# Seven block products for the queries of the first attention, its keys made ahead, its rotation in place

### Which function is being tuned?

```python
H, KV, HD, HID = (32, 8, 128, 512)
q = (x @ wq).reshape(B, T, H, HD).transpose(0, 2, 1, 3)
k = (x @ wk).reshape(B, T, KV, HD).transpose(0, 2, 1, 3)
v = (x @ wv).reshape(B, T, KV, HD).transpose(0, 2, 1, 3)
q = q * cos + _rotate_half(q) * sin
k = k * cos + _rotate_half(k) * sin
scores = jnp.einsum('bhtd,bhsd->bhts', q, repeat(k, 4)) * (1.0 / np.sqrt(HD))
att = jax.nn.softmax(jnp.where(causal, scores, -inf), axis=-1)
out = jnp.einsum('bhts,bhsd->bhtd', att, repeat(v, 4))
return out.transpose(0, 2, 1, 3).reshape(B, T, H * HD) @ wo
```

### Which lines change?

The rotated keys of all eight groups of the first attention become 16 units of the burst, are kept in DRAM (`xk_kept`) and read back into `KT` group by group. All eight groups make their queries by seven block products for each pair of heads. The sums of input and weights that this needs are formed as in the cross attention; the input's four sums lie in `cTh` and `cTl`, whose content (the context) goes to DRAM before and comes back in the seventh group. ScalarE copies the first product of a pair to `qT`, VectorE adds the other six there. Each query half is then rotated in place: two DMAs bring its partitions, halves swapped, to another buffer, VectorE multiplies both by cosine and sine, GpSimd subtracts. The masked scores have one buffer for two, the loaded values one for two. The rest is renamed semaphores, homes and orders.

```diff
-    + [("xval", q, b) for q in range(QUADS) for b in range(B)]\
+    + [("xval", 0, b) for b in range(HB)] + [("xkey", g, half) for g in range(GROUPS) for half in range(2)]\
+    + [("xval", 0, b) for b in range(HB, B)] + [("xval", 1, b) for b in range(B)]\
     + [("key", g, half) for g in range(HB, GROUPS) for half in range(2)]
-X_UNITS, LATE = 3 * B, 5 * B
-WOVEN = LATE - 6
+X_UNITS, LATE = 3 * B, 7 * B
+X_KEYS = X_UNITS + HB
+X_VALS = X_KEYS + 2 * GROUPS
+WOVEN = LATE - 8
...
-WINO_STEPS = [[], [(0, 1), (0, 2)], [(0, 6), (1, 1)], [(0, 7), (1, 6)], [(0, 4), (1, 7)], [(1, 2), (1, 4)],
-              [(0, 5), (1, 5)], [(0, 3)]]
+FIRST_X = SLOT_XATTN + WINO
+BLOCKED = [s for s in range(SLOT_ATTN, SLOT_MOE) if not SLOT_XATTN <= s < FIRST_X]
+WINO_STEPS = [[], [(0, 1), (0, 6), (1, 1)], [(1, 6), (0, 2), (0, 7)], [(1, 2), (0, 4)], [(1, 7), (1, 4)], [(0, 5)],
+              [(1, 5)], [(0, 3)]]
+AHEAD_PRODUCTS = WINO_STEPS[1:5] + [WINO_STEPS[5] + WINO_STEPS[6] + WINO_STEPS[7]]
 W_SLICE = {(0, 1): 0, (0, 2): 1, (0, 4): 2, (0, 6): 3, (0, 7): 4, (0, 5): 5, (0, 3): 3,
            (1, 1): 6, (1, 2): 7, (1, 4): 8, (1, 6): 9, (1, 7): 10, (1, 5): 11, (1, 3): 4}
-W_STEPS = [[(1, 1, 2), (1, 0, 3)], [(1, 0, 4), (1, 1, 3)], [(1, 1, 4)], [(1, 0, 5)], [(1, 1, 5)], [], [(2, 0, 1)],
+W_STEPS = [[(1, 0, 3), (1, 1, 2)], [(1, 0, 4), (1, 1, 3)], [(1, 1, 4)], [(1, 0, 5)], [(1, 1, 5)], [], [(2, 0, 1)],
            [(2, 0, 2), (2, 1, 1)]]
-W_OPS = [(0, 1), (0, 2), (1, 1), (1, 2), (0, 3), (1, 3)]
+FIRST_W_STEPS = [[(1, 0, 2), (1, 1, 1), (1, 0, 3)], [(1, 1, 2), (1, 0, 4), (1, 1, 3)]] + W_STEPS[2:]
+W_OPS = [(0, 1), (0, 2), (1, 1), (0, 3), (1, 2), (1, 3)]
+ROPED = [(0, 2), (1, 2), (0, 4), (1, 4), (0, 5), (1, 5), (0, 3), (1, 3)]
+ROPE_STEPS = {3: [0], 4: [1, 2], 5: [3], 6: [4], 7: [5], 0: [6], 1: [7]}
+SWAP_STEPS = {2: [0], 3: [1, 2], 4: [3], 5: [4], 6: [5], 7: [6], 0: [7]}
+FIRST_ROPES = {0: [5, 6], 1: [7]}
+FIRST_SWAPS = {0: [7], 1: []}
...
+        xk_kept = nc.dram_tensor("xk_kept", [GROUPS, P, TOK], F32).ap()
+        c_kept = nc.dram_tensor("c_kept", [2, P, NC, TOK], F32).ap()
...
+        def rotate(dve, bank, n):
+
+            dve.tensor_tensor(four(m1[:, n, :]), four(bank), cosT, ALU.mult)
+            for a in range(2):
+                s, d = slice((1 - a) * 64, (2 - a) * 64), slice(a * 64, a * 64 + 64)
+                sn = cst[s, C_SIN:C_SIN + P].unsqueeze(1).to_broadcast([64, HB, P])
+                op = dve.tensor_tensor(four(m2[d, n, :]), four(bank[s, :]), sn, ALU.mult)
+            return op
+
+        def xk_dve(dve, u):
+
+            dve.wait_ge(u_product, u + 1)
+            if u >= X_KEYS + 2:
+                dve.wait_ge(u_staged, u - 1)
+            rotate(dve, u_bank(u), u % 2).then_inc(xk_m, 1)
+
+        def xk_pool(pool, u):
+
+            pool.wait_ge(xk_m, u - X_KEYS + 1)
+            pool.wait_ge(u_staged, u)
+            pool.wait_ge(u_kept[place_of(u)], kept_of(place_of(u), u))
+            pool.tensor_tensor(stage(u), m1[:, u % 2, :], m2[:, u % 2, :], ALU.add).then_inc(u_staged, 1)
...
+        def roped_part(dve, s, pair, m, bank):
+
+            p16, p167 = m1[:, pair, :], m2[:, pair, :]
+            q, next_q = qT[:, 2 * pair, :], qT[:, 2 * pair + 1, :]
+            if s == SLOT_ATTN:
+                if m in (6, 7):
+                    dve.wait_ge(u_staged, X_VALS)
+                if pair == 1 and m == 4:
+                    dve.wait_ge(u_kept[2], kept_of(2, LATE))
+                if pair == 1 and m == 5:
+                    dve.wait_ge(u_kept[1], kept_of(1, LATE))
+                    dve.wait_ge(u_kept[3], kept_of(3, LATE))
+            if m == 2:
+                return dve.tensor_tensor(q[:, 0:HALF], bank, q[:, 0:HALF], ALU.add)
+            if m == 6:
+                return dve.tensor_tensor(p16, bank, q[:, 0:HALF], ALU.add)
+            if m == 7:
+                return dve.tensor_tensor(p167, bank, p16, ALU.add)
+            if m == 4:
+                return dve.tensor_tensor(next_q[:, 0:HALF], bank, p167, ALU.add)
+            if m == 5:
+                dve.tensor_tensor(next_q[:, HALF:TOK], bank, p167, ALU.add)
+                return dve.tensor_tensor(q[:, HALF:TOK], bank, p16, ALU.add)
+            if m == 3:
+                return dve.tensor_tensor(q[:, HALF:TOK], bank, q[:, HALF:TOK], ALU.add)
...
+        def rope_of(r):
+
+            pair, m = ROPED[r % B]
+            head, half = 2 * pair + (m in (4, 5)), int(m in (3, 5))
+            return (SLOT_ATTN + r // B, pair, m), qT[:, head, half * HALF:(half + 1) * HALF]
+
+        def swap_sp(sp, r):
+
+            product, q = rope_of(r)
+            sp.wait_ge(*q_evacuated(product))
+            if r == 0:
+                sp.wait_ge(xs_lo, NC)
+            if r >= 2:
+                sp.wait_ge(attn.roped, r - 1)
+            for a in range(2):
+                d, o = slice(a * 64, a * 64 + 64), slice((1 - a) * 64, (2 - a) * 64)
+                sp.dma_start(swapped[r % 2][d, :], q[o, :]).then_inc(swap_in[r % 2], 16)
+
+        def rope_dve(dve, r):
+
+            product, q = rope_of(r)
+            dve.wait_ge(*q_evacuated(product))
+            dve.wait_ge(swap_in[r % 2], 32 * (r // 2 + 1))
+            dve.tensor_tensor(four(q), four(q), cosT, ALU.mult)
+            dve.tensor_tensor(four(swapped[r % 2]), four(swapped[r % 2]), sinT, ALU.mult).then_inc(attn.rope_m, 1)
+
+        def rope_pool(pool, r):
+
+            pool.wait_ge(attn.rope_m, r + 1)
+            q = rope_of(r)[1]
+            pool.tensor_tensor(q, q, swapped[r % 2], ALU.subtract).then_inc(attn.roped, 1)
...
+                if not G.cross:
+                    pe.wait_ge(G.roped, g * B + (half + 1) * HB)
...
-            for t in range(REP + 1):
-                pe_tile(pe, G, (0, t, 0))
-                u_pe(pe, WOVEN + t)
+            for k in range(HB):
+                u_pe(pe, WOVEN + k)
+                for pair, m in AHEAD_PRODUCTS[k]:
+                    q_product_pe(pe, (SLOT_ATTN, pair, m))
+            u_pe(pe, LATE - 4)
+            u_pe(pe, LATE - 3)
+            u_pe(pe, LATE - 2)
             pe_scores(pe, G, 0)
             u_pe(pe, LATE - 1)
             pe_scores(pe, G, 1)
-            for t in range(2):
-                pe_tile(pe, G, (0, t, 1))
+            for pair, m in AHEAD_PRODUCTS[HB]:
+                q_product_pe(pe, (SLOT_ATTN, pair, m))
...
+                if not G.cross and g == GROUPS - 2 and b == B - 1:
+                    act.wait_ge(q_product, PRODUCT[SLOT_XATTN - 1, 1, 5] + 1)
+                    for half in range(2):
+                        cols = slice(half * HALF, (half + 1) * HALF)
+                        act.dma_start(cTh[:, :, cols].bitcast(F32), c_kept[0, :, :, cols]).then_inc(c_back[half], 16)
+                        act.dma_start(cTl[:, :, cols].bitcast(F32), c_kept[1, :, :, cols]).then_inc(c_back[half], 16)
...
-        def dve_rope(dve, G, tile):
-
-            if G.cross:
-                return
-            j = G.place[tile]
-            n, bank = j % 2, pA[j % 2]
-            dve.wait_ge(G.tile_ready, j + 1)
-            if j >= 2:
-                dve.wait_ge(G.roped, j - 1)
-            dve.tensor_tensor(four(m1[:, n, :]), four(bank), cosT, ALU.mult)
-            for a in range(2):
-                s, d = slice((1 - a) * 64, (2 - a) * 64), slice(a * 64, a * 64 + 64)
-                sn = cst[s, C_SIN:C_SIN + P].unsqueeze(1).to_broadcast([64, HB, P])
-                op = dve.tensor_tensor(four(m2[d, n, :]), four(bank[s, :]), sn, ALU.mult)
-            op.then_inc(G.rope_m, 1)
...
+            for h in range(GROUPS):
+                xk_dve(dve, X_KEYS + 2 * h)
+                xk_dve(dve, X_KEYS + 2 * h + 1)
+                if h in (1, 3, 5):
+                    xs_dve(dve, G, h // 2 + 1)
+            xs_dve(dve, G, 4)
+            xs_dve(dve, G, 5)
+            xs_dve(dve, G, 6)
+            xs_dve(dve, G, 8)
+            for k in range(3):
+                for pair, m in AHEAD_PRODUCTS[k]:
+                    q_product_dve(dve, (SLOT_ATTN, pair, m))
+            rope_dve(dve, 0)
+            for pair, m in AHEAD_PRODUCTS[3]:
+                q_product_dve(dve, (SLOT_ATTN, pair, m))
+            for r in (1, 2, 3):
+                rope_dve(dve, r)
             dve_maxima(dve, G, 0)
+            dve_recip(dve, G, 0)
             dve_maxima(dve, G, 1)
-            dve_recip(dve, G, 0)
-            dve_rope(dve, G, (0, 0, 1))
+            for pair, m in AHEAD_PRODUCTS[HB]:
...
+            for h in range(GROUPS):
+                xk_pool(pool, X_KEYS + 2 * h)
+                xk_pool(pool, X_KEYS + 2 * h + 1)
+                if h + 2 < GROUPS:
+                    split_lo(pool, ("tile", SLOT_ATTN + h + 2, K_TILE))
+                if h in (3, 4):
+                    w_split_pool(pool, SLOT_ATTN, 0, h - 2)
+                if h == 5:
+                    w_split_pool(pool, SLOT_ATTN, 1, 1)
+                if h == 6:
+                    w_sums_pool(pool, SLOT_ATTN, 0)
```

(223 more changed lines are left out.)

489 lines of the change are left out of this document (237 added, 252 removed).

### What did one profiled run look like?

How to read it: one execution, slowest core, us unless ns; L and a number is a source line. 1 busy time by engine, 2 the same in 40 slices (tenths; PEclk the granted TensorE clock), 3 DMA queues, 4 the chain that set the end, 5 groups by cost and what they waited for, 6 DMA issues and landing times.

```text
span 1328.3 us, 18673 instructions
## 1 busy us (share of the span) xinstructions
PE 1293.0 (97%) x6632; PEld 1081.2 (81%) x6632; DVE 820.5 (62%) x1518; ACT 587.2 (44%) x1748; POOL 621.7 (47%) x558
## 2 busy tenths in 40 slices
PE   7998999999999999999999999999999999999897
PEld 6877778888888888888888878888888888888676
DVE  4345241587777777777777655746565665656746
ACT  6445223344444444444444535554554545545510
POOL 4522324455555555555555434464564645544400
PEclk9999999999999999999999999999999999999999
DMA  6132124121111111111111320212121121211001
GB/s 227 56 112 87 49 79 158 64 57 48 40 49 40 49 40 51 46 48 40 49 40 41 95 80 33 62 34 80 35 78 41 55 72 40 64 56 56 17 0 64
DMA packets 56442, 80.82 MB, mean 61 GB/s; under 512 B 5024, under 2 KB 21664, under 8 KB 56352
## 3 DMA queue, kind: packets, MB, share of 16 engines
q1 hardware_dynamic: 56208, 79.38, 19.0%
q10 hardware_dynamic: 144, 0.26, 0.1%
HBM read 64.94 MB, written 14.68 MB: 60 GB/s over the span
## 4 chain that ended last, share of the span: by engine, by line
PE 91%; DVE 5%; ACT 2%; issue 1%; DMA 0%; POOL 0%; SPq 0%; DVEq 0%; ACTq 0%; POOLq 0%
PE ps L326 15%; PE ps L328 14%; PE ps L327 14%; PE ps L333 11%; PE ps L340 11%; PE ps L334 11%; PE ps L1044 8%; PE ps L1027 4%; PE ps L372 1%; DVE xTl L381 1%; PE ps L1645 1%; PE ps L1745 1%; ACT prob L1178 1%; DMA qT<-in_ctx 0%; DVE PTl L1325 0%
## 5 line engine op out<-in xcount | busy, mean ns | idle before, releaser
L333 PE MATMUL ps<-wouth,OTh 128*128 128x512 f32 x528 | 207.1, 392 | 3.9 <-DVE x L1342 2.5
L334 PE MATMUL ps<-woutl,OTh 128*128 128x512 f32 x528 | 206.3, 391 | 0.0
L326 PE MATMUL ps<-xTh,wtl 128*128 128x512 f32 (+2 forms) x496 | 202.8, 409 | 3.3 <-DVE xTl L381 3.3
L328 PE MATMUL ps<-xTh,wth 128*128 128x512 f32 (+2 forms) x496 | 194.4, 392 | 0.0
L327 PE MATMUL ps<-xTl,wth 128*128 128x512 f32 (+2 forms) x496 | 193.6, 390 | 0.0
L1439 POOL TENSOR_TENSOR prob<-prob,rsum 128x512 f32<-128x512 f32 x128 | 133.1, 1040 | 126.3 <-DVE rsum L1360 126.3
L1342 DVE TENSOR_TENSOR x<-ps,x 128x512 f32<-128x512 f32 x128 | 88.5, 691 | 154.1 <-PE ps L340 154.1
L1178 ACT ACTIVATE prob<-sm,nbias 128x128 f32<-128x128 f32 x256 | 99.8, 391 | 165.5 <-DVE nbias L1356 165.5
L1434 POOL TENSOR_TENSOR qT<-m 128x512 f32<-128x512 f32 x64 | 82.7, 1292 | 165.7 <-DVE m L1320 165.6
L1178 ACT ACTIVATE prob<-ps,nbias 128x128 f32<-128x128 f32 x256 | 90.8, 367 | 141.1 <-DVE nbias L1356 141.1
L340 PE MATMUL ps<-wouth,OTl 128*128 128x512 f32 x528 | 141.7, 390 | 0.0
(11 more groups left out here) (213 smaller groups left out, 2599.9 us busy)
## 6 DMA issues: line engine op xcount, KB each, us to landing
raw<-in_w_tile SPq DMA_DIRECT2D x91, 256.0 KB, 2.6
raw<-in_w_out SPq DMA_DIRECT2D x72, 256.0 KB, 2.6
v_kept<-qT SPq DMA_DIRECT2D x32, 256.0 KB, 2.0
VT<-v_kept SPq DMA_DIRECT2D x32, 256.0 KB, 3.5
raw<-in_w_val SPq DMA_DIRECT2D x16, 256.0 KB, 3.0
KT<-k_kept SPq DMA_DIRECT2D x16, 256.0 KB, 3.1
qT<-in_ctx SPq DMA_DIRECT2D x8, 256.0 KB, 6.1
x<-in_x SPq DMA_DIRECT2D x8, 256.0 KB, 6.2
```

The lines of the kernel that those rows point to most:

```text
L326: pe.matmul(o, wl, xh, start=first, stop=False)
L328: return pe.matmul(o, wh, xh, start=False, stop=last)
L333: pe.matmul(o, wh, xh, start=(k == 0), stop=False)
L334: pe.matmul(o, *((wh, xl) if late == "stationary" else (wl, xh)), start=False, stop=False)
```

### What were the times without the change?

| | before |
|---|---|
| median of 3 runs | 1330.75 us (1330.38 to 1331.13) |
| profiled execution, its own time | 1330.53 us |
| its span | 1328.3 us |
| TensorE busy | 1293.0 us (97%), 6632 matmuls |
| VectorE busy | 820.5 us (62%) |
| ScalarE busy | 587.2 us (44%) |
| GpSimd busy | 621.7 us (47%) |
| granted clock of TensorE | 0.996 of full |
| chain that ended last | PE 91%, DVE 5%, ACT 2% |

### What was predicted before the run?

TensorE was taken to bound the kernel where the change acts. 1330.75 - 21.9 saved + 6 (1 for tight steps, 4 before first scores, 1 for context reload) = 1314.9 us; 1314 expected, between 1307.5 and 1326.

### Faster or slower?

Slower: a run takes 11.4% more time than it did.

The changed kernel takes 1483.73 us (1481.64 to 1485.63) beside 1330.94 us for the kernel before: a ratio of 1.1144, with a 95% interval of 1.1131 to 1.1157. It is 152.8 us slower. The profiled execution took 1485.63 us, its span is 1483.5 us.

A forecast was written before the change was run, and what follows sets the result against it.

The forecast's parts named there:

- TensorE's saving of 21.9 us: First attention: twelve matmuls less in each of eight groups, 96 x 0.228 us; key halves only move to the burst, same price.
- The slack in steps 1 to 3: First attention's groups: slack should take up the tight steps 5 and 6; 0 to 0.5 us lost per group, say 1.
- 6.1 us against 6.1: Steps 5 and 6 of a group: TensorE's 6.1 us against about 6.1 of VectorE, the tightest place.
- 14 + 2 readings of PSUM: VectorE per group: at 0.69 us each, with 16 rotation operations some 21 us, replacing 30 operations of 20.7; load stays 49.
- The way to the other side: Attention: VectorE's in-order swap waits set the pace, 3 us lost per group, 6 around: 1339 us; slower by over 0.2%: 0.08.
- GpSimd "may come to 45": First attention's groups: GpSimd, at 35 us now, gains sums and splits of weights and may come to 45 us.
- 4 us for the stretch ahead of the first scores: Burst to first scores: input sums and splits, then chain product, swap by DMA, rotation, GpSimd cost TensorE 4 us.
- 1 us for bringing back the context: Before the late keys: reloading the context operands by DMA may cost another 1 us.

### Why was the prediction wrong?

The forecast was 1314 us; 1483.73 was measured, on the other side of the kernel before (1330.94). The main cause is the place of the swap DMAs in the issue queue: moved ahead of the weight loads of the same step, with nothing else changed, they made the kernel 82 us faster (1401.68 us). The second is GpSimd's work and its order: with its rotation subtractions and weight sums cut to a few columns on top of that, the kernel took 1351.19 us, 50.5 less. That cut is more than the change had added (29.2 us of GpSimd a group are left, where the kernel before has 35.2), so it shows that TensorE waits on GpSimd's chain, not the price of the new sums alone.

Point by point:

- **TensorE's saving of 21.9 us** (96 matmuls at 0.228 us, the keys only moved). The matmuls are gone, 6536 for 6632, and with the rotations of VectorE and GpSimd and the weight sums cut to a few columns a group takes 57.7 us, near the 57.1 forecast. The saving is real and was buried.
- **The slack in steps 1 to 3 "should take it up, with 0 to 0.5 us lost per group, say 1"** (1 us in the sum for all eight groups). This is the step that failed. A group took 75.1 us instead of 57.1: 13.2 us of idle TensorE and 4.8 us of slower clock. The forecast weighed VectorE's busy time against TensorE's, 6.1 us against 6.1, as if rotations could start when their step came. VectorE's busy time came out as forecast (49.52 us a group; the forecast counted 14 + 2 readings of PSUM, VectorE makes 14, and some of its operations took longer beside GpSimd's); what was added were waits of 10.4 us for swaps, in an engine that works in order and has the scores' maxima, the output's low part and the residual add behind the rotation.
- **The way to the other side was named with a mechanism near the true one and too small a price**: swap waits that let VectorE set the pace, 3 us lost a group, 1339 us. The runs show 18 us a group. What was missed is that the waits close a ring: swap behind load, load behind GpSimd's split, split behind GpSimd's subtraction, subtraction behind VectorE's rotation, rotation behind the swap. A turn took 9.7 to 10.8 us while TensorE had 6.1 to 7.5 us of work for it. The swap's own way matters little: with all but the first swap DMAs left out the kernel took 1397.52 us, with all of them ahead of the loads 1401.68.
- **GpSimd "may come to 45", in a group of 57.1 us, with no wait priced for it.** Busy for 41.99 us a group it was, and not harmless: it works in order, and the probabilities stand behind a subtraction, two splits and four sums. Between 566.92 and 575.15 us it did all of these in one go, and TensorE waited 3.94 us for the probabilities at the end. Its subtractions and sums cut short give 50.5 us once the queue is in order; VectorE's rotation, cut short as well, only 7.6 more (1343.58 us).
- **4 us for the stretch ahead of the first scores.** It was 21.1 us (the first scores came 64.9 us later, 43.8 of them for the sixteen key halves), the term next in size. The sixteen key halves were saved to DRAM every 3.24 us (213.8 to 262.4 us, fifteen intervals), not every 2.74; in that stretch VectorE was busy for 41.40 and GpSimd for 39.78 of 48.60 us, and TensorE waited 6.6 us for VectorE's rotations of keys. Then TensorE waited 5.2 us for a value unit that ScalarE could not read out, because in its order a weight split stood first which waited for GpSimd's sums, and 4.2 us right before the first scores, for what the profile does not show.
- **1 us for bringing back the context.** From the cross attention's first queries to the end the two kernels differ by 0.8 us. By its waits, the last group before them shows no wait of TensorE for this transfer.

The account of the 174.9 us between 1308.8 (1330.75 - 21.9) and 1483.7: 82 for the queue, 58 for the work cut from the two engines, and 35 left. By the trace of the kernel with all of these cuts, 18.6 of the 35 lie ahead of the first scores (they start at 310.7 us instead of 248.3, of which 43.8 are the key halves) and 17.3 in the first attention (485.3 us instead of 533.7 - 65.7 = 468.0); behind the first attention 0.8 are gained. Of the 17.3, 9.2 are waits for weights that GpSimd split late, 7.5 of them before 420 us; the rest was not taken apart. The clock has its part in the first two terms: for the same matmuls of the first attention (2441 and 2442 in the traces) TensorE was busy for 513.65 us in the changed kernel, at a granted clock of 0.91, and for 472.64 in the kernel with all the cuts, at 0.99.

### What carries over to other kernels?

Before a transfer is put into a queue that works in order, list what stands ahead of it in the queue, what each of these waits for, and whether that leads back to the one who waits for the transfer; a busy share says nothing of such a ring. Put small urgent transfers ahead of prefetches. When work moves to an engine that is off the critical path but hands over one operand per step, look at the longest run of instructions ahead of that operand, not at the sum.

### What did the runs show of the hardware?

VectorE and GpSimd lengthen each other's operations where VectorE reads two operands from SBUF. In the kernel with the swaps ahead of the loads, GpSimd's timeline and VectorE's at the same moment (start us, us, instruction):

```profile
511.99 1.67 POOL L1017 TENSOR_TENSOR qT<-qT,VT 128x512 f32<-128x512 f32 x1 [3.06 <-DVE VT L1011]
514.29 1.29 POOL L1017 TENSOR_TENSOR qT<-qT,sm 128x512 f32<-128x512 f32 x1 [0.63 <-DVE sm L1011]
```

```profile
511.83 0.69 DVE L1010 TENSOR_TENSOR qT<-qT,cst 128x512 f32<-128x512 f32 x1
512.43 1.78 DVE L1011 TENSOR_TENSOR sm<-sm,cst 128x512 f32<-128x512 f32 x1
514.13 0.68 DVE L1502 TENSOR_TENSOR x<-ps,x 128x512 f32<-128x512 f32 x1
```

The subtraction, 1.27 us when alone, starts in a VectorE operation and takes 1.67; VectorE's next, 0.68 alone, starts in the subtraction and takes 1.78, that is until 0.55 us after the subtraction's end. The next subtraction, at 514.29, runs beside operations of VectorE that read PSUM and one operand of SBUF, and both keep their times, 1.29 and 0.68. In the stretch ahead of the first scores of the kernel after, VectorE's input sums and their splits (1024 columns from SBUF) meet GpSimd's weight splits and sums:

```profile
262.33 3.40 POOL L1069 TENSOR_TENSOR wtl<-raw,wth 128x256 fp32r<-128x256 f32 x2
265.80 1.59 POOL L1077 TENSOR_TENSOR raw<-raw 128x256 f32<-128x256 f32 x1
...
269.93 0.73 POOL L1083 TENSOR_TENSOR raw<-raw 128x256 f32<-128x256 f32 x1
```

```profile
261.25 2.20 DVE L1097 TENSOR_TENSOR sm<-xTh,xTl 128x1024 f32<-128x1024 f32 x1
263.37 3.44 DVE L1118 TENSOR_TENSOR cTl<-qT,cTh 128x1024 fp32r<-128x1024 f32 x2
```

Of two weight sums of 256 columns, one takes 1.59 us at 265.80 beside VectorE's split, and one 0.73 at 269.93, where VectorE stands idle. The Trainium skill, "SBUF — State Buffer", section "SBUF: two separate sides", describes a pair of ports that the two engines share and that one operation holds to its end, a VectorE operation with two SBUF inputs among them when GpSimd's operation reads SBUF; the trace agrees. In the kernel before, the rotation read PSUM and a constant (`m<-ps,cst`); in place it reads SBUF twice. How much time it costs the kernel was not tried apart. On the side of VectorE: with the swaps ahead of the loads, its 693 instructions of the first attention took 399.4 us, and 381.3 with GpSimd's subtractions and sums cut short, so part of the 50.5 us of that cut may have come this way.
